# Attention times V with the two parts of V side by side: one matmul of 512 columns in place of two of 256

**Profile.** The page is one execution under the profiler, slowest core; times in us unless marked ns, Lnnn a source line. Parts: engine busy times, 40 slices in busy tenths (PEclk is TensorE's granted clock), DMA queues, the critical chain, the costliest instruction groups (busy, mean ns, idle before and its releaser), DMA issues. The chain is left out here.

```text
span 1112.4 us, 23294 instructions
## 1 busy us (share of the span) xinstructions
PE 1060.0 (95%) x8071; PEld 1014.4 (91%) x8071; DVE 859.4 (77%) x2229; ACT 550.0 (49%) x1218; POOL 212.4 (19%) x265
## 2 busy tenths in 40 slices
PE   7999999999999999999649999999999999999868
PEld 6889999899999999998549999999999999999858
DVE  6878777777776776666638888888888888888568
ACT  3434444433434343444316656656656666666334
POOL 1001111110111111011211212222222212222270
PEclk9999999999999999999969999999999999999979
DMA  3212111110111101001667666676676666676566
GB/s 101 78 44 63 62 54 58 44 53 24 54 48 39 39 29 44 20 30 40 154 154 233 221 239 225 224 247 218 216 252 220 219 245 220 211 251 221 168 227 228
DMA packets 117346, 153.39 MB, mean 138 GB/s; under 512 B 14940, under 2 KB 99102, under 8 KB 117280
## 3 DMA queue, kind: packets, MB, share of 16 engines
q1 hardware_dynamic: 110464, 135.71, 37.9%
q0 software_dynamic: 6816, 16.83, 4.2%
HBM read 123.85 MB, written 30.49 MB: 139 GB/s over the span
## 5 line engine op out<-in xcount | busy, mean ns | idle before, releaser
L1088 ACT ACTIVATE mid<-ps_h,b1s 128x256 f32<-128x256 f32 x312 | 132.5, 481 | 167.7 <-PE ps_h L41 163.3
L1054 POOL DMA_INDIRECT expert_rows<-esb,eidx x78 | 78.4, 1005 | 364.4 <-DVE esb L1203 343.4
L533 ACT ACTIVATE scores<-scores,negm 128x512 f32<-128x512 f32 (+2 forms) x144 | 98.8, 687 | 79.9 <-DVE negm L814 79.9
L808 DVE CUSTOM_DVE_ANT_0 scores<-ps_s,causal 128x512 f32<-128x512 f32 (+2 forms) x144 | 93.0, 646 | 38.1 <-PE ps_s L41 25.5
L1189 DVE CAST midTh<-mid 128x512 fp32r<-128x512 f32 x156 | 72.6, 466 | 54.4 <-ACT mid L1088 54.4
L1191 DVE TENSOR_TENSOR midTl<-mid,midTh 128x512 fp32r<-128x512 f32 x156 | 109.6, 703 | 5.3
L486 POOL DMA_INDIRECT routed_rows<-trow,slot x64 | 62.8, 982 | 238.2 <-DVE slot L892 211.9
L39 PE MATMUL ps_e<-w20h,midTh 128*128 128x256 f32 x320 | 92.0, 288 | 0.0
L39 PE MATMUL ps_h<-xrTh,w10h 128*128 128x256 f32 x320 | 90.6, 283 | 1.4 <-DVE xrTl L1182 1.4
L41 PE MATMUL ps_e<-w20h,midTl 128*128 128x256 f32 x320 | 90.6, 283 | 0.0
L40 PE MATMUL ps_e<-w20l,midTh 128*128 128x256 f32 x320 | 90.5, 283 | 0.0
(11 more groups left out here) (240 smaller groups left out, 3564.0 us busy)
## 6 DMA issues: line engine op xcount, KB each, us to landing
scores<-in_L_ffn_W_dram SPq DMA_DIRECT2D x40, 1024.0 KB, 7.5
w1r<-in_L_ffn_W_dram SPq DMA_DIRECT2D x19, 1024.0 KB, 5.1
w2r<-in_L_ffn_W_dram SPq DMA_DIRECT2D x19, 1024.0 KB
xr<-routed_rows SPq DMA_DIRECT2D x39, 257.0 KB, 2.7
yt<-expert_rows SPq DMA_DIRECT2D x16, 512.0 KB, 5.8
b2s<-in_L_ffn_b_dram SPq DMA_DIRECT2D x39, 128.0 KB, 3.0
xn<-in_L_attn_x_dram SPq DMA_DIRECT2D x16, 256.0 KB, 2.8
xres<-in_L_attn_x_dram SPq DMA_DIRECT2D x32, 128.0 KB, 2.6
```

What stands on the lines that cost most here:

```text
L533: nc.scalar.activation(p, p, ACT.Exp, bias=negm[:, i:i + 1], scale=SCALE, accum_out=lsum[:, i, c:c + 1]).then_inc(exp_done, 1)
L808: dve.tensor_tensor_reduce(scores[:, g % NS, 0:w], ps_s[g % 2][:, 0:w], mask, 1.0, NEG, ALU.add, ALU.max, mxs[:, i, c:c + 1]).then_inc(sco ...
L1054: pool.indirect_dma_start(yk, bass.IndirectOffsetOnAxis(ap=eidx[p][:, s:s + 1], axis=0), esb[p][:, s, :], None, bounds_check=K2 * S - 1, o ...
L1088: r = nc.scalar.activation(mid[:, h, :], ps_h[q % 2][:, k * TS:(k + 1) * TS], ACT.Relu, bias=b1s[p][:, h:h + 1])
```

**Old kernel.**

| quantity | value |
|---|---|
| time, median of 3 runs | 1116.85 us (1116.28 to 1117.39) |
| the profiled execution: its time, and its span | 1114.45 us, 1112.4 us |
| TensorE (PE) busy | 1060.0 us, 95% of the span |
| VectorE (DVE) busy | 859.4 us, 77% |
| ScalarE (ACT) busy | 550.0 us, 49% |
| GpSimd (POOL) busy | 212.4 us, 19% |
| matmuls | 8071 |

**Task.**

```python
def attn(x, Qw, Kw, Vw):              # x: (1, 4096, 256), already layer-normed
    Q, K, V = x @ Qw, x @ Kw, x @ Vw
    scores = einsum('bqd,bkd->bqk', Q, K) / sqrt(256) + causal_mask
    return einsum('bqk,bkd->bqd', softmax(scores), V)
x = x + attn(layernorm(x), Qw, Kw, Vw)
x = x + ffn(layernorm(x), ...)        # x @ W_in, top 2 of 8 experts (256 -> 1024 -> 256), @ W_out
```

**Patch.** V's high and low parts become one tile, with the two parts of a key tile next to each other. In `pv` the high part of P is matmul'ed once with both (512 columns, into all of the PSUM bank), then the low part of P with V's high part (256 columns, into the first half of the bank). A finished query tile then has its sum in two halves; the normalisation becomes two operations of VectorE in a row, the second waiting for the first, each of which scales one half and adds it. The number of columns that pass through TensorE is the same as before.

```diff
-            V = [sb(f"V{k}", [P, NT, D], F32R) for k in "hl"]
+            V = sb("V", [P, NT, 2, D], F32R)
...
-                        hi(it, V[0][:, 2 * it[1]:2 * it[1] + 2, :])
+                        hi(it, V[:, 2 * it[1]:2 * it[1] + 2, 0, :])
...
-                            last = mm3(pe, ps_o[i % 2][:, 0:D], [p[:, k * P:(k + 1) * P] for p in PT[g % 2]],
-                                       [v[:, kt, :] for v in V], kt == 0, kt == i)
+                            ph, pl = (p[:, k * P:(k + 1) * P] for p in PT[g % 2])
+                            pe.matmul(ps_o[i % 2][:], ph, V[:, kt].rearrange("p k d -> p (k d)"),
+                                      start=(kt == 0), stop=False)
+                            last = pe.matmul(ps_o[i % 2][:, 0:D], pl, V[:, kt, 0, :], start=False, stop=(kt == i))
...
-                        lo(it, V[1][:, at, :], V[0][:, at, :])
+                        lo(it, V[:, at, 1, :], V[:, at, 0, :])
...
+                        link(dve, dve.scalar_tensor_tensor(x2[i % 2][:], ps_o[i % 2][:, D:2 * D], rden[:, 1:2],
+                                                           xres[i % 2][:], ALU.mult, ALU.add))
                         dve.scalar_tensor_tensor(x2[i % 2][:], ps_o[i % 2][:, 0:D], rden[:, 1:2],
-                                                 xres[i % 2][:], ALU.mult, ALU.add).then_inc(fin_done, 1)
+                                                 x2[i % 2][:], ALU.mult, ALU.add).then_inc(fin_done, 1)
```

**Predicted.** The prediction took TensorE to bound attention, where the change acts. Its terms, -3.5 us for merged matmuls, +0.5 at the last query tile and +1.3 early, summed to -1.7 us: 1115.2 us, range 1112.8 to 1117.6.

**Outcome.** The edit hardly moved the run time (-0.42%).

| | kernel before | with the change |
|---|---|---|
| median of 6 runs | 1116.55 us (1116.28 to 1117.39) | 1112.23 us (1110.57 to 1113.89) |
| ratio to before | | 0.9958, 95% interval 0.9947 to 0.9970 |
| span of the profiled execution | 1112.4 us | 1110.4 us |

The change makes the kernel faster by 4.3 us by the medians, 4.7 us by the ratio, with an interval from 3.3 to 5.9 us. The kernel before differs by 3.8 us between the two sets, so times are compared within a set only.

What follows compares the result with a forecast made beforehand.

Steps and rivals of the forecast that it cites:

- within 0.2% of before: Whole kernel: time within 0.2% of the kernel before, chance 0.53; faster by more had 0.36, slower by more 0.11.
- TensorE bounds attention, so what its stream saves comes off the end.: Attention, about the first 547 us: TensorE is the limit, late busy for all of 100 us while VectorE is for 67.
- With the columns unchanged, only the fixed cost of a matmul can go.: Merged matmuls in attention: two of 256 columns cost 0.240 us, one of 512 0.230; elsewhere the saving is 0.005.
- The saving is 3.5 us.: TensorE in attention: merging over 528 key tiles saves 2.6 to 5.3 us, taken as 3.5.
- The second normalisation pass costs 0.5 us at the last query tile.: Last query tile of attention: its normalisation stands alone on the chain, so the added VectorE pass costs 0.5 us.
- It costs 1.3 us early in attention, where VectorE is busy for 82%.: Early attention, short query tiles: about 11 added passes, 5.5 us, on busy VectorE, of which 1.3 us reach TensorE.
- Late in attention the second pass is hidden.: Late attention: VectorE has 33 us of slack in 100, which hides most of the added 0.484 us passes.
- At worst, half the length of each longer normalisation reaches TensorE, about 1121.5 us.: Attention: 32 longer normalisations delay P's low part or scores by 15 us, half reaching TensorE; saving only 2.6 us.

Runs made afterwards that it cites:

- the second set of runs: The whole change run again on the follow-up chip, against the kernel before at 1112.71 us there: 1109.37 us, ratio 0.9970.
- the three other kernels: The whole change with its merged matmul taken apart (1112.96 us), with the second pass left out (1108.68 us), or with a third pass added (1112.99 us).

**Why the kernel became faster, and where the forecast missed.**

The forecast was 1115.2 us, 1.7 us faster than before, with a range down to 1112.8 us; the measured median was 1112.23 us. The direction was right, and its size was too small; within 0.2% of before, the outcome given the highest chance, did not come.

The main cause is the wider matmul. With the merged matmul taken apart into two of 256 columns again, and all else left as changed, the kernel took 1112.96 us; with it merged, on the same chip, 1109.37 us, 3.6 us less. The kernel before took 1112.71 us there. In the trace of these runs the change gains 8.7 ns for each pair of a query tile and a key tile (3.80 us over the 437 pairs between the normalisations of query tiles 6 and 29), and it gains the same without the second normalisation pass and nothing with the matmuls apart. The first trace of the change, from another set of runs, shows 8.3 ns. With each matmul a weight load goes away too; the runs don't tell the two apart.

- *TensorE bounds attention, so what its stream saves comes off the end.* Right: TensorE's own starts show about 8.5 ns less for each pair, and the start of the normalisation moves ahead by 8.7 ns for each pair from query tile 6 to tile 29.
- *With the columns unchanged, only the fixed cost of a matmul can go.* Right as far as the runs show: in a full stream four key tiles took 1.40 us instead of 1.44.
- *The saving is 3.5 us.* This step failed. It is 8.7 ns for each of 528 key tiles, 4.6 us. One stretch of the trace had given 10 ns and others 5, all from starts that the trace prints to 10 ns, and a value between 5 and 10 was taken on the low side, 6.6 ns. A difference of 9 ns cannot be read from single starts. Averages over the whole trace before come closer: in P times V and in the scores, matmuls with another of the same stream before and behind them took 119.5 ns for 256 columns and 231.5 ns for 512, a saving of 7.5 ns. The Trainium skill's page "TensorE: Matmul & The Clock Gate", section "Back-to-back issue gap", gives the gap between isolated matmuls at the full clock as the columns over 2.4 GHz and about 2.5 ns more, and says that in a stream the weight loads count too. An estimate by that formula is 2.5 ns saved for each merge, 1.3 us in all; this case's traces don't agree, with 120 ns for 256 columns, 230 ns for 512 and 8.7 ns saved.
- *The second normalisation pass costs 0.5 us at the last query tile.* Right: with nothing else to run, the two passes start 0.52 us apart.
- *It costs 1.3 us early in attention, where VectorE is busy for 82%.* This step failed too, the other way: no row gave the 1.3 us, it was a share let through of 5.5 us of passes. The first seven query tiles show 0.5 us, from the start of the first normalisation to that of the seventh: 41.83 us before and 42.31 us with the second pass and the matmuls unmerged. With both the pass and the merge it is 42.20 us, against 41.70 us with the merge alone. From 20 to 80 us TensorE waited longer at two places, for the low part of P (1.1 us instead of 0.9) and for the low part of the queries (0.7 us instead of 0.4).
- *Late in attention the second pass is hidden.* Right: with it and without it the stretch from query tile 6 to 29 took 422.31 and 422.30 us. The room is nearly used up, though: with a third pass of 484 ns the same stretch took 424.74 us and the kernel 3.6 us more.
- *At worst, half the length of each longer normalisation reaches TensorE, about 1121.5 us.* This did not come: of 15.5 us of second passes about 1 us reached the end by the traces, and 0.7 us by the medians with and without them. (Its own terms, 7.5 us less the saving of 2.6 us, add up to 1121.75 us.)

The terms as measured give -4.6 + 0.5 + 0.5 = -3.6 us, where the second set of runs showed -3.3 us. The first set, of six runs, showed -4.3 us, with an interval from -5.9 to -3.3. Whether the 0.7 us between is the spread of the runs or something that belongs to that set stays open; no term of the change was found for it. In that set's two traces attention ends only 0.05 us earlier than before, and 2.0 us are gained behind it, in stages that the change doesn't touch (last section). So of the 2.6 us that the forecast fell short, 1.1 us was the saving, 0.8 us the early cost, and 0.7 us has no cause shown. In both traces of the change VectorE's first copy out of PSUM also starts 0.4 us later than before; in the three other kernels it starts from 0.1 us earlier to 0.3 us later, so that this belongs to the change isn't shown.

**What to carry to other kernels.**

Where TensorE's stream bounds a stage, two matmuls of 256 columns that share the stationary operand can be worth merging into one of 512, even if the columns stay the same: here 8.7 ns for each merge, 4.6 us in 528 of them, of which 3.3 us, 0.3% of the kernel, was left at the end. What it adds elsewhere has to be priced by stage: a pass of 484 ns for each query tile, 15.5 us in all, cost about 1 us, and one more such pass cost 3.6 us more and took all of the gain. A saving of a few nanoseconds for each instruction is read as the time between two far milestones of the same stream, divided by the count, or as the mean over hundreds of starts, and not from two neighbouring ones.

**What the runs showed of the hardware that was not expected.**

The changed kernel was traced twice, once in each set of runs, and the two traces differ in TensorE's clock near the end of attention. Windows of the first trace and then of the second (us, busy us of each engine, granted clock, DMA share, GB/s):
```profile
538.80:542.10 3.30, 3.30 (x14) 2.92 (x13) 2.40 (x17) 0.79 (x2) 0.00 (x0) 0.51 0.01 3
```
```profile
537.40:540.00 2.60, 2.60 (x19) 2.39 (x20) 2.00 (x13) 0.69 (x3) 0.00 (x0) 1.00 0.01 3
```
The timelines of PE over the same steps, in the same order of traces:
```profile
538.66 0.18 PE L657 MATMUL ps_m<-sel,before 128*128 128x8 bf16 x1 [2.00 <-DVE sel L861]
...
538.77 1.01 PE L681 MATMUL ps_t<-ident,scores 128*128 128x128 f32 x4
...
542.13 0.68 PE L681 MATMUL ps_t<-ident,scores 128*128 128x128 f32 x4
```
```profile
537.36 0.18 PE L657 MATMUL ps_m<-sel,before 128*128 128x8 bf16 x1 [1.53 <-DVE sel L861]
...
537.46 0.63 PE L681 MATMUL ps_t<-ident,scores 128*128 128x128 f32 x4
...
539.35 0.60 PE L681 MATMUL ps_t<-ident,scores 128*128 128x128 f32 x4
```
TensorE had stood idle for 2.00 us in the one and 1.53 us in the other, waiting for VectorE's selection of experts. Behind it the clock was 0.51, the lower level of 1.2 GHz, in the first trace and full in the second, and the same steps took 3.36 us and 1.89 us: 1.5 us lost. In the kernel before an idle time of 1.88 us at that place was followed by the full clock, and so were idle times of 1.55 to 1.61 us in the other three kernels. The Trainium skill's page "TensorE: Matmul & The Clock Gate", section "What's actually happening", says that the number of matmuls at the low clock at the start of a kernel varies from run to run of the same kernel. No run here shows that at the start, where the granted clock was 1.00 in both traces; late in attention the two differ likewise, with 1.01 us against 0.63 us for the same four transposes. Together with a wait of 0.39 us at 505 us for the low part of P, this took away most of the first trace's lead. At the end of attention that trace was only 0.05 us ahead of the kernel before (the operation that writes the table of each tile's expert starts at 561.03 and 561.08 us). Its span is shorter by 2.0 us all the same: the first high part of an expert's middle layer was 0.75 us ahead (585.35 against 586.10 us) and the first sum of the last stage 2.03 us (1064.99 against 1067.02 us). What gained that time behind attention isn't shown. So a difference of a few microseconds between two spans can be made of such pieces and look like the right one.
